# A graph kernel whose second layer builds weighted flags on VectorE and half of its one-hot compares on ScalarE

**Profile.** One profiled execution on the slowest core, in us unless ns is written; L12 is line 12 of the kernel. 1 busy time (PEld: TensorE's weight loads), 2 busy tenths in 40 slices (PEclk: granted clock), 3 DMA queues, 4 the chain that ended last, 5 costly groups with the idle time before them and its releaser, 6 DMA issues.

```text
span 4230.3 us, 112123 instructions
## 1 busy us (share of the span) xinstructions
PE 3393.3 (80%) x24310; PEld 3103.3 (73%) x24311; DVE 3222.0 (76%) x9792; ACT 2538.1 (60%) x7173; POOL 3136.2 (74%) x3133
## 2 busy tenths in 40 slices
PE   6877777777777777777774889998998999899883
PEld 5766666666666666666664888888888888888882
DVE  4877777777777777777778788787877778787876
ACT  4655555555555555555546766676667666666765
POOL 6777777777777777777757777777777777777772
PEclk8999999999999999999987999999999999999995
DMA  7222222222222222222222222222222222222221
GB/s 156 67 59 58 58 59 59 59 58 59 58 59 59 58 58 58 58 59 58 59 46 65 59 58 58 55 58 58 58 58 58 58 55 58 58 58 58 55 51 37
DMA packets 224601, 253.50 MB, mean 60 GB/s; under 512 B 100945, under 2 KB 173650, under 8 KB 224258
## 3 DMA queue, kind: packets, MB, share of 16 engines
q0 software_dynamic: 99264, 211.16, 21.5%
q1 hardware_dynamic: 124994, 39.31, 4.0%
HBM read 238.61 MB, written 14.02 MB: 60 GB/s over the span
## 4 chain that ended last, share of the span: by engine, by line
POOL 46%; issue 25%; PE 16%; DVE 5%; DMA 5%; ACT 1%; DVEq 1%; POOLq 1%; SPq 0%; ACTq 0%
POOL rows L513 46%; PE psU L762 8%; PE psP L746 4%; DMA rows<-x_rows,idx_g 2%; PE psP L677 1%; DMA rows<-hi_rows,idx_g 1%; PE psU L624 1%; DVE picks L1360 1%; PE psU L628 1%; ACT x_sb L943 1%; DMA through_flat<-small 0%; DVE hj L1378 0%; DVE acc L1173 0%; DVE rows L1162 0%; POOLq L510 0%
## 5 line engine op out<-in xcount | busy, mean ns | idle before, releaser
L513 POOL DMA_INDIRECT rows<-hi_rows,idx_g x1664 | 1618.8, 973 | 508.5 <-issue 493.8
L513 POOL DMA_INDIRECT rows<-x_rows,idx_g x1412 | 1425.1, 1009 | 439.4 <-issue 412.9
L762 PE MATMUL psU<-x_parts,picks 128*128 128x256 f32 x9800 | 1278.8, 287 | 57.3 <-DVE picks L1360 57.3
L762 PEld LDWEIGHTS psU<-x_parts,picks 128*128 128x128 f32 x9800 | 1209.0, 193 | 57.5 <-issue 57.5
L624 PE MATMUL psU<-rows,ident 128*128 128x272 f32 x1664 | 493.9, 420 | 395.2 <-DMA rows<-hi_rows,idx_g 374.6
L886 ACT ACTIVATE S<-neg_iota,neg_local_g 128x128 f32<-128x128 f32 x1664 | 527.7, 389 | 375.4 <-DVE weight_g L1346 356.7
L746 PE MATMUL psP<-rows,S 128*128 x3328 | 567.1, 307 | 187.7 <-DMA rows<-x_rows,idx_g 111.6
L1378 DVE TENSOR_TENSOR hj<-hj,psP 128x129 f32 x1664 | 468.9, 282 | 283.9 <-PE psP L746 233.3
L746 PEld LDWEIGHTS psP<-rows,S 128*128 128x128 f32 x3328 | 469.2, 197 | 267.7 <-issue 241.4
L624 PEld LDWEIGHTS psU<-rows,ident 128*128 128x128 f32 x1664 | 291.5, 195 | 504.9 <-DMA rows<-hi_rows,idx_g 303.7
L1360 DVE TENSOR_SCALAR picks<-weighted,node_id 128x512 fp32r<-128x512 f32 x1225 | 587.6, 503 | 41.2 <-PE psU L762 31.1
(11 more groups left out here) (171 smaller groups left out, 3016.0 us busy)
## 6 DMA issues: line engine op xcount, KB each, us to landing
rows<-hi_rows,idx_g POOLq DMA_INDIRECT x1664
rows<-x_rows,idx_g POOLq DMA_INDIRECT x1412
starts<-starts_flat SPq DMA_DIRECT2D x832, 8.0 KB
starts<-starts_flat SPq DMA_DIRECT2D x832, 0.1 KB
ST<-edge_rows SPq DMA_DIRECT2D x50, 256.0 KB
through<-through_flat SPq DMA_DIRECT2D x208, 0.5 KB
hi_rows<-rows SPq DMA_DIRECT2D x12, 272.0 KB, 4.5
x_rows<-x_sb SPq DMA_DIRECT2D x7, 448.0 KB, 3.0
```

The costliest lines, as they stand in the source:

```text
L513: pool.indirect_dma_start(rows[:, slot(G) + k, 0:width], None, table, bass.IndirectOffsetOnAxis(ap=idx_g[:, slot(G) // K, k:k + 1], axis=0)) \
L762: mm = pe.matmul(U[:, e, :], picks[:, t % OHS, e * P:e * P + P], x1_parts_r[:, t, :, :].rearrange("p h c -> p (h c)"), start=(t == 0 and e ...
```

**Starting point.**

| what | value |
|---|---|
| median of three runs | 4234.13 us (4230.6 to 4234.76) |
| the profiled execution | 4232.16 us, span 4230.3 us |
| PE busy | 3393.3 us (80%) |
| DVE busy | 3222.0 us (76%) |
| ACT busy | 2538.1 us (60%) |
| POOL busy | 3136.2 us (74%) |
| chain that ended last | POOL 46%, issue 25%, PE 16%, DVE 5%, DMA 5% |

**Reference program.**

```python
x = _layernorm(x + _L0_gnn_ref(x, L0_gnn_w1, L0_gnn_w2, L0_gnn_a, src, dst), axis=-1)  # attention layer
x = _layernorm(x + _L1_gnn_ref(x, edge_weight, edge_index_t), axis=-1)                # weighted mean layer

# _L1_gnn_ref, 6250 nodes of 128 features, 206250 edges sorted by tgt
msgs = features[src] * edge_weights[:, None]
enhanced = jax.ops.segment_sum(msgs, tgt, num_segments=n_nodes)
counts = jnp.maximum(jax.ops.segment_sum(edge_weights, tgt, num_segments=n_nodes), EPS)
enhanced = enhanced / counts[:, None]
mask = (counts > EPS).astype(features.dtype)[:, None]
return features * (1.0 - 0.3 * mask) + enhanced * (0.3 * mask)
```

**Modification.** The weighted flags of the second layer are made by one VectorE operation a step, which compares the node numbers 0 to -127, copied to PSUM once, with the edges' and multiplies by the weight; ScalarE's squares, clamps and scalings for them go. ScalarE makes the one-hots of the odd node tiles by a square and a clamp of 128x512 each, VectorE those of the even tiles as before. The join of a shared batch stands after the first part of ScalarE's compares in the same group, and in VectorE's order one batch later. Beside what is shown, the sizes EVEN = 25 and ODD = 24 and the names of semaphores are added.

```diff
@@ -453,6 +455,8 @@
             pool.iota(neg_iota[:, :], [[-1, P]], base=0, channel_multiplier=0,
                       allow_small_or_imprecise_dtypes=True).then_inc(consts, 1)
             pool.iota(node_id[:, :], [[P, NT]], base=0, channel_multiplier=1,
+                      allow_small_or_imprecise_dtypes=True).then_inc(fills2, 1)
+            pool.iota(neg_node_id[:, :], [[-P, NT]], base=0, channel_multiplier=-1,
                       allow_small_or_imprecise_dtypes=True).then_inc(fills2, 1)
             pool.memset(acc[:, :, :, :], 0.0).then_inc(fills2, 1)
 
@@ -757,7 +761,10 @@
                 for t in tiles:
                     if t == 0 and not early(G, 3):
                         pe.wait_ge(share_rows, target - 1)
-                    pe.wait_ge(pick_ready, target * NT + (t + 1))
+                    if t % 2 == 0:
+                        pe.wait_ge(even_pick, target * EVEN + (t // 2 + 1))
+                    else:
+                        pe.wait_ge(odd_pick, target * ODD + (t // 2 + 1))
                     for e in range(B):
                         mm = pe.matmul(U[:, e, :], picks[:, t % OHS, e * P:e * P + P],
                                        x1_parts_r[:, t, :, :].rearrange("p h c -> p (h c)"),
@@ -877,34 +884,11 @@
                 width = min(NS - q * 4 * P, 4 * P)
                 act.activation(src_tile[:, q * 4 * P:q * 4 * P + width], bank[:, 0:width], ACT.Copy).then_inc(src_turned, 1)
 
-            def squares1(G, j):
-
-                act.wait_ge(local1_ready, number(G) * 2 + 2)
-                if not early(G, RING):
-                    act.wait_ge(sums1_ps, number(G) * (2 * J) + (2 * (j + 1) - 2 * RING * J))
-                for k in range(j * B, j * B + B):
-                    op = act.activation(S[:, slot(G) + k, :], neg_iota[:, :], ACT.Square, scale=-1.0,
-                                        bias=neg_local_g[:, parity(G), k:k + 1])
-                op.then_inc(square1_done, 1)
-
-            def flags1(G, j):
-
-                s0 = slot(G) + j * B
-                act.wait_ge(square1_done, number(G) * J + (j + 1))
-                act.activation(S[:, s0:s0 + B, :], S[:, s0:s0 + B, :], ACT.Relu, scale=-1.0, bias=one_col[:, :]).then_inc(relu1_done, 1)
-
-            def weigh1(G, j):
-
-                act.wait_ge(relu1_done, number(G) * J + (j + 1))
-                for k in range(j * B, j * B + B):
-                    op = act.activation(S[:, slot(G) + k, :], S[:, slot(G) + k, :], ACT.Copy, scale=weight_g[:, parity(G), k:k + 1])
-                op.then_inc(S1_ready, 1)
-
             def make_id(G, target, turn, buf):
 
                 act.wait_ge(shared_in[buf], (turn + 1) * 16)
                 if not early(G, 2):
-                    act.wait_ge(pick_ready, (target - 1) * NT)
+                    act.wait_ge(even_pick, (target - 1) * EVEN)
                 act.activation(shared_id[buf], shared_src[:, buf, :], ACT.Copy).then_inc(id_made, 1)
 
             def take_shared(G):
@@ -914,24 +898,40 @@
                 act.wait_ge(sums1_ps, number(G) * (2 * J))
                 act.activation(rows[:, s0:s0 + B, 0:C], psU[G[1] // 2 % 2][:, :, 0:C], ACT.Copy).then_inc(share_half, 1)
 
+            def odd_picks(G, j):
+
+                target, buf, tiles = part_of(G, j)
+                odd = [t for t in tiles if t % 2]
+                for t in odd:
+                    if t == 1:
+                        act.wait_ge(id_made, target + 1)
+                    if not (early(G, 0) and t < OHS):
+                        act.wait_ge(pick_used, target * NT + (t + 1 - OHS))
+                    act.activation(picks[:, t % OHS, :], shared_id[buf % 2], ACT.Square, bias=neg_node_id[:, t:t + 1]).then_inc(odd_square, 1)
+                for t in odd:
+                    act.wait_ge(odd_square, target * ODD + (t // 2 + 1))
+                    act.activation(picks[:, t % OHS, :], picks[:, t % OHS, :].bitcast(fp32), ACT.Relu, scale=-1.0, bias=one_col[:, :]) \
+                        .then_inc(odd_pick, 1)
+
             def weave1(G):
 
-                if not early(G, 1) and is_shared(near(G, -1), J - 1):
-                    take_shared(near(G, -1))
                 if G[1] % 2 == 0 and not (isinstance(G[0], int) and half(G) + 1 >= SHARED):
                     make_id(G, half(G) + 1, G[0] + (G[1] // 2 + 1) // 2, (G[1] // 2 + 1) % 2)
                 for j in range(J):
-                    squares1(G, j)
-                    if not (early(G, 1) and j == 0):
-                        weigh1(*((G, j - 1) if j else (near(G, -1), J - 1)))
-                    flags1(G, j)
+                    if part_of(G, j) is not None:
+                        odd_picks(G, j)
+                    if j == 0 and is_shared(G, J - 1):
+                        take_shared(G)
 
             for rnd in range(2):
                 if rnd == 1:
                     act.wait_ge(sums_ps, NS // 2)
                     make_id((0, 0), 0, 0, 0)
+                    act.wait_ge(x1_out, 16 * CHUNKS)
+                    act.wait_ge(low_made, CHUNKS)
+                    for j in range(J):
+                        odd_picks((0, -1), j)
                     groups1(act, weave1)
-                    weigh1(last_group(), J - 1)
                 for c in range(CHUNKS + 1):
                     if c < CHUNKS:
                         act.wait_ge(fin_var[rnd], c + 1)
@@ -1340,8 +1340,6 @@
 
             def next_local1(G):
                 at = ds(number(G) * K, K)
-                if not (isinstance(G[0], int) and number(G) < 2):
-                    dve.wait_ge(S1_ready, number(G) * J - J)
                 dve.tensor_copy(neg_local_g[:, parity(G), :], neg_local[:, at]).then_inc(local1_ready, 1)
                 dve.tensor_copy(weight_g[:, parity(G), :], weight[:, at]).then_inc(local1_ready, 1)
 
@@ -1357,7 +1355,16 @@
                     dve.wait_ge(id_made, target + 1)
                 if not (early(G, 0) and t < OHS):
                     dve.wait_ge(pick_used, target * NT + (t + 1 - OHS))
-                dve.tensor_scalar(picks[:, t % OHS, :], shared_id[buf % 2], node_id[:, t:t + 1], None, ALU.is_equal).then_inc(pick_ready, 1)
+                dve.tensor_scalar(picks[:, t % OHS, :], shared_id[buf % 2], node_id[:, t:t + 1], None, ALU.is_equal).then_inc(even_pick, 1)
+
+            def flag1(G, k):
+
+                if k % B == 0 and not early(G, RING):
+                    dve.wait_ge(sums1_ps, number(G) * (2 * J) + (2 * (k // B + 1) - 2 * RING * J))
+                op = dve.tensor_scalar(S[:, slot(G) + k, :], psC[:, 0:P], neg_local_g[:, parity(G), k:k + 1],
+                                       weight_g[:, parity(G), k:k + 1], ALU.is_equal, ALU.mult)
+                if k % B == B - 1:
+                    op.then_inc(S1_ready, 1)
 
             def take_shared(G):
 
@@ -1382,29 +1389,39 @@
                 next_idx1(near(G, 3))
                 next_local1(near(G, 1))
                 node_tiles(G)
+                dve.wait_ge(local1_ready, number(G) * 2 + 4)
                 for j in range(J):
                     at = (G, j + 1) if j + 1 < J else (near(G, 1), 0)
                     target, buf, tiles = part_of(*at) or (0, 0, [])
+                    tiles = [t for t in tiles if t % 2 == 0]
                     for i in range(B):
                         add1(G, j * B + i)
+                        flag1(near(G, 1), j * B + i)
                         for t in tiles[len(tiles) * i // B:len(tiles) * (i + 1) // B]:
                             pick(at[0], target, buf, t)
-                        if i == 1 and j == 0 and is_shared(G, J - 1):
+                        if i == 1 and j == 1 and is_shared(G, J - 1):
                             take_shared(G)
 
             dve.wait_ge(src_turned, len(turn_banks))
             for g in range(3):
                 next_idx1((0, g))
             next_local1((0, 0))
+            dve.tensor_copy(psC[:, 0:P], neg_iota[:, :]).then_inc(iota_ps, 1)
             for c in range(CHUNKS):
                 low(c)
+            dve.wait_ge(iota_ps, 1)
+            dve.wait_ge(local1_ready, 2)
+            dve.wait_ge(sums_ps, NS // 2)
+            for k in range(K):
+                flag1((0, 0), k)
             dve.wait_ge(x1_out, 16 * CHUNKS)
             dve.wait_ge(low_made, CHUNKS)
             for j in range(J + 1):
                 at = ((0, -1), j) if j < J else ((0, 0), 0)
                 target, buf, tiles = part_of(*at)
                 for t in tiles:
-                    pick(at[0], target, buf, t)
+                    if t % 2 == 0:
+                        pick(at[0], target, buf, t)
             dve.wait_ge(acc1_zero, 1)
             groups1(dve, weave1)
             dve.wait_ge(added1, NS)
```

More of the change, by code:

```diff
@@ L76, in graph_kernel @@
     OHS = 7
+    EVEN, ODD = -(-NT // 2), NT // 2
     ALIGN = 32
@@ L113, in graph_kernel @@
         node_id = sb("node_id", [P, NT])
+        neg_node_id = sb("neg_node_id", [P, NT])
         eps_col = sb("eps_col", [P, 1])
@@ L236, in graph_kernel @@
```

(6 more changed lines are left out.)

**Effect.** Change in run time: -0.77%.

The kernel after takes 4201.21 us (median of six runs, 4197.22 to 4202.22) against 4233.20 us (six runs, 4230.60 to 4238.08) before: 32 us less, a ratio of 0.9923 with a 95% interval of 0.9912 to 0.9933. The span of the profiled execution is 4199.2 us.

The account below looks back on a forecast made before the run. GpSimd's gather issue was taken to bound the second layer, half of the time, with the first unchanged. Half of the compares' disturbance, 1400 x 32 ns = 45 us, off 4233.20 us gave 4188 us, range 4148 to 4236.

Parts of the forecast that it names:

- GpSimd sets the pace: Second layer: GpSimd issues each gather in about 1009 ns, 0.3 us before the next, almost never waiting; 36.6 us a pair.
- The compares on VectorE lengthen the gathers beside them: Second layer: VectorE's compares disturb GpSimd, 65 ns a gather over 944 ns, about 90 us over 1400 gathers.
- The flags read PSUM and disturb as little as the adds: Second layer: VectorE's 32 new small flags a pair read PSUM like the adds and should disturb gathers as little.
- Half of the disturbance goes: 32 ns of 65 a gather, 45 us: Second layer: moving 24 of 49 compares a pair to ScalarE saves half the disturbance, 1400 x 32 ns = 45 us.
- The work moved lies off the path: Second layer, a pair: VectorE loses 12 us and gains 9 us; ScalarE's new work, 30.5 us, fits in 36.6.
- The way to the slower side: Second layer: ScalarE's operations do not overlap, 37.3 us a pair, TensorE and gathers wait; near 4270 us; slower: chance 0.13.

**Why the prediction was right, and where a size was off.**

The forecast was 4188 us with a range of 4148 to 4236; 4201.21 us were measured, 32 us faster than before where 45 had been forecast. The main cause of the measured outcome is that VectorE makes fewer compares with their input in SBUF beside the gathers (25 in a pair of groups in place of 49), and that GpSimd's 1412 gathers of the second layer became shorter by it, 987 ns against 1009: their busy time fell from 1425.1 to 1393.3 us, 31.8 us, while the idle time before them stayed at 439.4 us.

**GpSimd sets the pace.** Right. A gather starts 0.30 us after the last one ended, before and after. When every engine's load changed (in 500 us, ScalarE 338 to 438 us busy, VectorE 404 to 414), the time followed the gathers.

**The compares on VectorE lengthen the gathers beside them.** Right, and shown by runs. With the odd tiles' compares of the kernel before narrowed to 32 of 512 columns and nothing moved, a gather took 966 ns and the kernel 4169.45 us. With every second batch's numbers read from PSUM, the gathers beside those compares took 944 ns and beside the others 988 ns, in one execution, though the compares from PSUM are the longer ones (743 ns against about 515). The Trainium skill, "SBUF — State Buffer", section "Who interferes with whom", states that a VectorE instruction with at most one SBUF input does not contend with GpSimd outside its two-port modes, in which it also takes the ports that it shares with GpSimd, and that one in such a mode does. These traces agree, 944 ns against 988, if the compares from SBUF run in such a mode; no row names the mode, and that they are shorter than those from PSUM is what speaks for it.

**The flags read PSUM and disturb as little as the adds.** Right. With flags and no compares beside them the gathers take 943 ns, as the 944 ns of before without either. With the flags reading their 128 numbers from SBUF and nothing else changed, the flags ran shorter (356 ns against 404), a gather took 1038 ns and the kernel 4270.86 us. This one operand is worth 70 us, more than twice the change's whole gain.

**Half of the disturbance goes: 32 ns of 65 a gather, 45 us.** This is the term that was mis-sized. 22 ns went, 1412 times: 31 us. The sum took the disturbance as so much for each compare. A pair of groups has 28 gathers, and VectorE made 49 full compares (of all 512 columns) in it before and makes 25 after. Before, 66 ns x 28 / 49 are 38 ns for a compare; after, 43 ns x 28 / 25 are 48 ns, so the remaining ones cost more each. The traces show that it counts which gathers a compare touches, and when. Between 2400 and 3900 us a gather with no full compare running in its first 944 ns took 944 ns in both kernels (89 gathers before, 947 at most; 343 after, 949 at most). Before, 1051 of 1140 gathers had one or more beside them, 1.96 on average, and took 1016 ns; after, 817 of 1160 had, 1.36 on average, and took 1006 ns. Half of the compares went, but the share of gathers that meet one fell only from 92% to 70%. When the compare starts matters as well. After, 237 gathers had a compare that started within 300 ns behind their own start, and averaged 944 ns; 180 had one that started up to 200 ns ahead of it, and averaged 1137 ns. Lines of one of each, kernel after:

```profile
3201.54 0.95 POOL L517 DMA_INDIRECT rows<-x_rows,idx_g  x1 [0.31 <-issue]
3201.65 0.47 DVE L1358 TENSOR_SCALAR picks<-logits,node_id 128x512 fp32r<-128x512 f32 x1
...
3202.56 0.48 DVE L1358 TENSOR_SCALAR picks<-logits,node_id 128x512 fp32r<-128x512 f32 x1
3202.80 1.05 POOL L517 DMA_INDIRECT rows<-x_rows,idx_g  x1 [0.30 <-issue]
```

With 25 full compares and 24 narrowed to 32 columns, in the order of the kernel before, the gather stood at 966 ns, 22 ns over the undisturbed 944, half of the 43 ns that 25 compares cost in the new order. The order differs: the kernel before often makes two compares back to back where the kernel after makes each singly, between a flag and an add. That the order sets which compares start at a costly moment is only argued; no run changed the order alone, and it stays open.

**The work moved lies off the path.** Right in the outcome, off in two figures that did not count. ScalarE was put at 30.5 us a pair of groups and is busy 1308 us of 1500, at 36.2 us a pair 31.6 us. VectorE's flag was put at 0.28 us by the adds and takes 0.40, 13 us a pair in place of 9. The forecast did not say that ScalarE had to be kept from waiting, though. With the join of the shared batch put back to its earlier place the kernel took 4213.22 us, about 12 us more by the medians, but its five runs spread from 4196.81 to 4228.31. In the longest of them ScalarE waits at the join for the old batch's last product (2.57 us in one case) and TensorE then for the next odd one-hots (1.85 us). The granted clock of TensorE was lower as well (0.938 to 0.947 against 0.951 to 0.954), and the two parts are not told apart. No run moved the join alone in the kernel before, so whether a later join has a gain of its own is not shown.

**The way to the slower side** was that ScalarE's operations would not overlap and would pass 37 us a pair. They overlap: three clamps of 0.71 us take 1.93 us. TensorE waited for ScalarE's one-hots only 1.4 us at the products and 9.8 us at the weight loads in the whole layer.

**What to carry to other kernels.**

When GpSimd's issue of indirect DMAs sets the pace, look at how long one issue takes in stretches with and without each VectorE operation, and multiply the difference by their number; idle times show nothing of it. Then try VectorE's operations with their input in PSUM, even where they run longer by it: here 743 ns in place of about 515 still took 44 ns off the mean gather beside them. Such a cost is not a fixed sum for each operation, so halving the operations need not halve it: count the gathers that meet one, and look at when it starts.

**What the runs showed that had not been expected.**

A VectorE compare with two SBUF inputs (tensor-tensor, 0.68 us) lengthens the gathers more than the single-input form of 0.50 us. With the 25 even compares of the kernel after in that form a gather took 1027 ns in place of 987 and the kernel 4254.19 us; with the 24 odd ones of the kernel before, 1038 ns in place of 1010 and 4270.47 us. The Trainium skill, "SBUF — State Buffer", section "Who interferes with whom", states that a VectorE instruction with two SBUF inputs contends with a GpSimd instruction that reads SBUF, and not with one that only writes it. A gather reads its row numbers from SBUF (idx_g in its rows), and the longer gathers agree with that. The section also infers that a tensor-tensor operation, which takes only the read side, leaves GpSimd's making of DMA descriptors alone. For these gathers that does not hold: all of the 83 ns over the undisturbed 944 would be missing by it. Which part of a gather's issue is held up, no run shows.

VectorE's operation of 128x128 with two per-partition scalars took 404 ns from PSUM and 356 ns from SBUF, where an add of 128x129 from PSUM took 284 ns.
